# Causal attention with a gated Hadamard feed-forward: five reorderings around the meeting of two blocks

## The diff under test

Six edits. The third fold of the up and gate weights (number 2) runs behind the first chunk's keys instead of its queries. The last early up product is read from its bank in the second block and not in the first, and the bank is entered as held. In the round where scores first appear (number 5), the first scores use pair B, and the first tile pair A. The low part of the value weights is made on GpSimd instead of VectorE, its high part is copied earlier on ScalarE, and the second chunk's reciprocal roots come ahead of GpSimd's first down fold. The output weights' high and low parts are made in round 5 instead of round 4. The transfers of the late gates and inputs (`load_rest`) are issued in round 76 instead of 75.

```diff
 UG_PARTS = (2, 0, 3, 1)
-FOLDS = {(-1, 0): (0,), (-1, 1): (1,), (0, 0): (2,), (0, 2): (3,), (1, 1): (4,), (1, 2): (5,)}
+FOLDS = {(-1, 0): (0,), (-1, 1): (1,), (0, 1): (2,), (0, 2): (3,), (1, 1): (4,), (1, 2): (5,)}
 folds_at = lambda k, place: FOLDS.get((k, place), ())
...
+LAST_EARLY = jobs_in(LAST, PLACES - 1)[-1]
+holder[early_bank[LAST_EARLY]] = LAST_EARLY
+
...
     early = len(jobs) if now else len(jobs) // 2
-    for what, banks in zip(s0 + s1, (PAIR_A, PAIR_C, PAIR_A if scores_first(z) else PAIR_B, PAIR_B) if tiles
+
+    one, other = (PAIR_B, PAIR_A) if z == NR else (PAIR_A, PAIR_B)
+    for what, banks in zip(s0 + s1, (one, PAIR_C, one if scores_first(z) else other, other) if tiles
                            else (PAIR_A, PAIR_B, PAIR_A, PAIR_B)):
         pair_of[what] = banks
-    pair_of.update(zip(tiles, (PAIR_B, PAIR_B if scores_first(z) else PAIR_A, PAIR_C, PAIR_C) if now
+    pair_of.update(zip(tiles, (other, other if scores_first(z) else one, PAIR_C, PAIR_C) if now
                        else (PAIR_B, PAIR_C, PAIR_B, PAIR_C)))
...
         give(what, pair_of[what])
-    spare = [0, 1] if tiles else [4, KEPT] if z < NROUND - 1 else [KEPT, 4]
+    spare = list(one) if tiles else [4, KEPT] if z < NROUND - 1 else [KEPT, 4]
     ends_kept = kept_open or any(j[0] == 'down' for j in jobs)
...
         scale_ok, had_ok, d_fold = (sem('scale_ok'), sem('had_ok'), sem('d_fold'))
-        wq_hi, wq_ok = (sem('wq_hi'), sem('wq_ok'))
+        wq_hi, wq_ok, wv_ok = (sem('wq_hi'), sem('wq_ok'), sem('wv_ok'))
         prod, w_hi, w_lo = (sem('prod'), sem('w_hi'), sem('w_lo'))
...
                                pattern=[[-1, 2 * P]], channel_multiplier=1)
+            pool.wait_ge(wq_hi, 2)
+            pool.tensor_tensor(wqkv_lo[:, :, 2 * D:], wqkv[:, :, 2 * D:], wqkv_hi[:, :, 2 * D:].bitcast(F32),
+                               op=ALU.subtract).then_inc(wv_ok, 1)
+            rsqrt(1)
             fold_down(0)
-            rsqrt(1)
             ups = lambda k, place: [j for j in jobs_in(k, place) if j[0] == 'up']
...
                 folds(k, 2)
-                pe.wait_ge(wq_ok, 2)
+                pe.wait_ge(wv_ok, 1)
                 values(k)
...
             take_xh(0)
+            act.wait_ge(qkv_in[1], 16)
+            act.copy(wqkv_hi[:, :, 2 * D:], wqkv[:, :, 2 * D:]).then_inc(wq_hi, 1)
             for i in folds_at(-1, 1):
                 weights_high(i)
-            act.wait_ge(qkv_in[1], 16)
-            act.copy(wqkv_hi[:, :, 2 * D:], wqkv[:, :, 2 * D:]).then_inc(wq_hi, 1)
             ups = lambda k, place: [j for j in jobs_in(k, place) if j[0] == 'up']
...
                         gate_tanh(act, ps, sh, bank, *j[1:])
-                    elif j[0] == 'up':
+                    elif j[0] == 'up' and j != LAST_EARLY:
                         take_up(act, ps, sh, bank, *j[1:])
-                    elif ends_turn(j):
+                    elif j[0] == 'down' and ends_turn(j):
                         outer_tanh(act, ps, sh, bank, *j[1:3])
...
-            def weights_rest(part):
-                cols = slice(0, 2 * D) if part == 0 else slice(2 * D, 3 * D)
-                dve.wait_ge(wq_hi, part + 1)
-                dve.tensor_tensor(wqkv_lo[:, :, cols], wqkv[:, :, cols], wqkv_hi[:, :, cols].bitcast(F32),
+            def weights_rest():
+                dve.wait_ge(wq_hi, 1)
+                dve.tensor_tensor(wqkv_lo[:, :, 0:2 * D], wqkv[:, :, 0:2 * D], wqkv_hi[:, :, 0:2 * D].bitcast(F32),
                                   op=ALU.subtract).then_inc(wq_ok, 1)
...
             dve.tensor_tensor(sh.half_both[:, :], sh.half_gate[:, :], ws_ug[:, 0:IB], op=ALU.mult).then_inc(scales_ok, 1)
-            weights_rest(0)
+            weights_rest()
             for i in folds_at(-1, 0):
...
                 weights_low(i)
-            weights_rest(1)
             for k in range(NCHUNK):
...
                             store_gate(eng, scr, sh, n, o)
-                if z == LAST_FEATURES + 2:
+                if z == LAST_FEATURES + 3:
                     load_rest()
...
+            take_up(act, ps, sh, early_bank[LAST_EARLY], *LAST_EARLY[1:])
             for z in range(NROUND):
...
                     exponentials(now[0], now[1] + 1, 1)
-                if z == NR - 1:
+                if z == NR:
                     act.wait_ge(wo_in, 16)
...
                     job(j)
-                if z == NR - 1:
+                if z == NR:
                     dve.wait_ge(wo_high, 1)
```

## The computation

```python
xn = layernorm(x)                                  # x: 4 x 1024 x 256
Q, K, V = xn @ Wq.T, xn @ Wk.T, xn @ Wv.T          # 16 heads of 16, rotary on Q and K
pattern = softmax(mask(Qr @ Kr.T * 16 ** -0.5))    # causal
s = (pattern @ V) @ Wo.T
h = fwht(xn * SU_ug) / 64                          # Hadamard transform over 256
up, gate = h @ W_up.T * (ws_up * 64), h @ W_gate.T * (ws_gate * 64)
h = fwht(silu(gate) * up * SU_dp) / 64             # Hadamard transform over 1024
g = silu(h @ W_down.T * (Wscale_dp * 64))
out = x + s * g
```

## The kernel as it stood

| what | before |
|---|---|
| time, median of 3 runs | 811.64 us |
| the profiled execution | 810.57 us, span 808.8 us |
| TensorE (PE) busy | 788.3 us, 97% of the span, 5232 matmuls |
| VectorE (DVE) busy | 566.1 us, 70% |
| ScalarE (ACT) busy | 498.1 us, 62% |
| GpSimd (POOL) busy | 410.7 us, 51% |
| granted TensorE clock, mean | 0.999 |

### One profiled run, no edit

The page is one execution under the profiler, slowest core; times in us unless marked ns, Lnnn a source line. Parts: engine busy times, 40 slices in busy tenths (PEclk is TensorE's granted clock), DMA queues, the critical chain, the costliest instruction groups (busy, mean ns, idle before and its releaser), DMA issues. The chain is left out here.

```text
span 808.8 us, 14555 instructions
## 1 busy us (share of the span) xinstructions
PE 788.3 (97%) x5232; PEld 480.4 (59%) x5232; DVE 566.1 (70%) x1022; ACT 498.1 (62%) x686; POOL 410.7 (51%) x471
## 2 busy tenths in 40 slices
PE   9999999999999999999999999999999999999987
PEld 4678888888765455554555555555555555555544
DVE  5776545455687777777878777787777777777637
ACT  4566355463635777657677666677666677666472
POOL 3868678584643463321755433267462236745233
PEclk9999999999999999999999999999999999999999
DMA  9163444344441222333333452334344333445222
GB/s 320 72 198 104 157 156 157 105 138 148 171 115 47 54 79 71 88 107 94 107 115 108 110 170 93 94 107 131 120 108 145 97 103 95 130 126 166 74 83 73
DMA packets 61247, 95.71 MB, mean 118 GB/s; under 512 B 10552, under 2 KB 27640, under 8 KB 61176
## 3 DMA queue, kind: packets, MB, share of 16 engines
q1 hardware_dynamic: 59176, 92.42, 37.3%
q10 hardware_dynamic: 2000, 2.36, 0.9%
HBM read 57.54 MB, written 36.95 MB: 117 GB/s over the span
## 5 line engine op out<-in xcount | busy, mean ns | idle before, releaser
L1558 ACT ACTIVATE probs<-ps 128x1024 f32<-128x1024 f32 (+1 forms) x320 | 292.5, 938 | 98.9 <-PE ps L1385 96.8
L1679 DVE TENSOR_REDUCE mx<-ps 128x4 f32<-128x512 f32 (+1 forms) x192 | 215.7, 1133 | 60.4 <-PE ps L1362 39.3
L1243 POOL TENSOR_SCALAR_AFFINE_SELECT probs<-probs 128x256 f32<-128x256 f32 (+1 forms) x192 | 92.5, 485 | 258.1 <-ACT probs L1558 257.7
L1674 DVE CUSTOM_DVE_ANT_0 ps<-ps,tri 128x512 f32<-128x512 f32 (+1 forms) x256 | 154.3, 650 | 47.8 <-PE ps L1362 47.8
L1407 PE MATMUL ps<-probs,v_ones 128*32 128x512 f32 (+3 forms) x1584 | 157.0, 486 | 0.1
L1385 PE MATMUL ps<-q_s,k_s 64*128 64x512 f32 (+3 forms) x768 | 144.9, 402 | 7.0 <-DMA q_s<-shift 1.5
L1362 PE MATMUL ps<-k_s,q_s 48*128 48x512 f32 (+3 forms) x768 | 135.6, 383 | 3.9 <-DVE mx L1674 1.3
L1385 PEld LDWEIGHTS ps<-q_s,k_s 64*128 64x128 f32 x768 | 67.3, 184 | 110.5 <-issue 61.9
L1362 PEld LDWEIGHTS ps<-k_s,q_s 48*128 48x128 f32 x768 | 69.6, 185 | 63.1 <-ACT probs L1558 34.2
L393 POOL TENSOR_TENSOR a_sb<-a_sb,u_sb 128x512 f32<-128x512 f32 x64 | 83.3, 1308 | 45.2 <-ACT u_sb L366 23.0
L338 PE MATMUL ps<-xh,wug_hi 128*128 128x512 f32 x256 | 105.7, 413 | 0.4 <-DVE rot L890 0.4
(11 more groups left out here) (150 smaller groups left out, 1051.9 us busy)
## 6 DMA issues: line engine op xcount, KB each, us to landing
scr_qk<-kinds SPq DMA_DIRECT2D x64, 256.0 KB, 2.4
q_s<-scr_qk SPq DMA_DIRECT2D x64, 128.0 KB, 2.8
k_s<-scr_qk SPq DMA_DIRECT2D x64, 128.0 KB, 3.0
scr_heads<-o_raw SPq DMA_DIRECT2D x30, 256.0 KB, 2.1
scr_v<-v_st SPq DMA_DIRECT2D x16, 256.0 KB, 2.9
q_s<-scr_qk SPq DMA_DIRECT2D x64, 64.0 KB, 2.9
k_s<-scr_qk SPq DMA_DIRECT2D x64, 64.0 KB, 3.0
v_raw<-scr_v SPq DMA_DIRECT2D x16, 256.0 KB, 2.9
```

The source lines that it names most:

```text
L1243: pool.affine_select(out=part, in_=part, compare_op=ALU.is_ge, fill=0.0, base=0, pattern=pattern, channel_multiplier=-1).then_inc(cut, 1)
L1558: act.activation(probs[:, n % 2, p, :, 0:w], ps[:, bank:bank + 2, 0:w], ACT.Exp, scale=SCALE).then_inc(exp_ok, 1)
L1674: last = dve.tensor_tensor_reduce(part_of, part_of, sh.tri[:, CH - w:CH], 1.0, LOWEST, ALU.add, ALU.max, mx[:, v % 2, kind, h, i % TPC:i % ...
L1679: last = dve.tensor_reduce(out[:, :, pairs[0]:pairs[0] + n], ps[:, banks[0]:banks[0] + 2, 0:n * w].rearrange('p e (x k) -> p e x k', x=n), ...
```

## A guess before measuring

TensorE, busy 788.3 of 808.8 us, was taken as the bound. Terms of 1.1 + 0.6 + 0.7 + 1.0 = 3.4 us, cut to 3.1 for tile-read waits, came off 811.64 us: 808.5 us, between 805.6 and 811.4 us.

## Measured

The edit hardly moved the run time (-0.41%).

The kernel after takes 808.61 us (median of 8 runs, 807.94 to 809.4), against 811.16 us (median of 8) before. The ratio on record is 0.9959, with a 95% interval of 0.9946 to 0.9972. The two medians alone would give 0.9969; a larger set of 33 runs of the kernel before, timed with the experiments, has a median of 811.9 us, and against that one the ratio is 0.9959 as well.

The account below looks back on a forecast made before the run.

Parts of the forecast that it names:

- four terms: Whole kernel: first block 1.1, meeting 0.6, first scores 0.7 and late transfers 1.0 us, 3.4 us in sum, 3.1 taken.
- TensorE sets the pace: Whole kernel: TensorE is busy 788.3 of the 808.8 us span, so only its idle stretches can be won.
- The late transfers: Late rounds: a row load behind three large transfers costs 1.1 of 1.5 us; issuing them later wins 1.0 us.
- The first block: Second chunk's transposes: roots ahead of GpSimd's 5.15 us fold ready the rows some 4 us earlier, winning 1.1 us.
- The meeting: Between the blocks: TensorE waits 1.0 us behind ScalarE's 0.69 us copy; moving it behind the meeting wins 0.6 us.
- The first scores: First scores: waits of 0.8 us for banks and 0.6 us for exponentials; 0.7 of 1.4 us won.
- The strongest way to a slower kernel: Moved casts delay exponentials and tile reads 2 us, moved transfers delay head loads, new waits eat gains: 813.0 us; slower 0.06.

## Review

### Why the prediction was right, and where it missed

It said 808.5 us, between 805.6 and 811.4 us, with no difference over 0.5% as the likeliest; measured are 808.61 us, 2.55 us less than the 811.16 us of before by the medians, 3.3 us by the ratio 0.9959 (0.9946 to 0.9972), and 2.8 us between the executions whose mean granted clock was 0.999 or more (811.1 and 808.3 us). The main cause of the gain is that TensorE, which is busy 97% of the span, no longer waits in two places: about 1.2 us in the first block, where rows of the second chunk were late, and 1.0 us in round 75, where a small load was late. The meeting of the two blocks adds 0.3 us and the first scores 0.1 us. That is 2.6 us, where the prediction's four terms were 3.4 us, of which it took 3.1. That the time came out within 0.2 us of the forecast is in part luck: two of the four terms were too large, and what made up for them, some 0.5 us by the clock, was not in the prediction.

- **TensorE sets the pace, so only its waits can be won.** Right. The busy time stayed (788.3 and 789.4 us), and every stretch in which TensorE gained is one in which it had waited.
- **The late transfers: 1.0 us, by a row load that no longer stands behind three large transfers.** Right. The 100 us up to the scores that use that load took 99.31 us before and 98.29 after. With this edit alone the kernel took 810.16 us, ratio 0.9976 (0.9964 to 0.9987); with only this edit taken out of the kernel after, the wait came back as 1.85 us and the time was 809.64 us, 1.0 us more. The wait is not a fixed 1.1 us: in four traces with the old order it was 1.15, 1.18, 1.76 and 1.85 us.
- **The first block: 1.1 us, by roots ahead of a fold.** Right in mechanism: with the reciprocal roots ahead of GpSimd's fold the rows were started nearly 5 us earlier, and TensorE no longer waited for them. With the first block's edits alone the kernel took 810.35 us, ratio 0.998 (0.9967 to 0.9993); its three edits were not run one by one. Over several executions the size is right too: from the first queries to a down product at 137 us three traces with the old order take 121.5 us on average and four with the new one 120.3 us. The match is in part luck, as the wait that the prediction priced at 1.1 us was 1.15 us in the trace that it read and 0.5 us in the two others with the old order; short pauses around the moved fold make up the rest. Not foreseen was how VectorE and GpSimd meet. In the kernel after TensorE waits 1.0 us at 41.7 us (0.4 before) for VectorE to turn the queries: VectorE now comes to its last down fold at 32.4 us, while GpSimd rotates, and the fold takes 3.52 us for 2.35 us. With that fold left out but for 4 of 256 columns the wait was gone and TensorE reached the gate 1.0 us earlier. But the new order is not alone in this: in the two other traces with the old one a step of VectorE that takes 0.17 us alone took 2.35 and 1.95 us beside GpSimd's first fold, and TensorE waited 1.2 us for the turned queries. The Trainium skill's page "SBUF — State Buffer" states, under "Who interferes with whom", that a VectorE instruction with two inputs in SBUF contends with a GpSimd instruction that reads SBUF, that such contention is an exclusive lock, and that the order of issue decides who blocks. The trace agrees: the fold and the rotation are two such instructions, and even an addition and a subtraction on 16 columns took 1.49 us beside the rotation of 1.29 us.
- **The meeting: 0.6 us.** Half of it was left. TensorE's gap between its last matmul of the first block and its first of the second shrank by 0.62 us, from 1.43 to 0.81 us, as predicted, but the second tile needs the bank that the moved copy still reads and waits 0.37 us for it. With the copy moved alone 0.35 us were left 12 us later. The prediction took back 0.3 us in all, for tile reads of VectorE; this wait for ScalarE's copy was not among them.
- **The first scores: 0.7 of 1.4 us.** This is the step that missed most: 0.1 us was won. The scores did start 0.9 us earlier (26.44 for 27.33 us from a landmark in round 1), but 0.8 us were given back in the next 48 us. Two things took them. The first tile, which now has the pair with the late bank, waits 0.4 us, which the prediction had seen; as the old wait of 0.55 us for exponentials behind it has shrunk to 0.1 us, 0.3 us of the lead are gone 4 us after the first scores. And the output weights' casts of 0.69 and 0.42 us on VectorE now stand ahead of a tile read in a round where TensorE waits for it, 0.5 us. With the casts moved on to round 3 instead, that wait was gone and 0.5 us were won (47.95 for 48.44 us). The prediction named these casts and took off half of the sum for them and the tile together; they left 0.1 of the 1.4 us.
- **The strongest way to a slower kernel: casts that hold the round by 2 us, and moved transfers that delay the next head loads.** The casts held it by 0.5 us, and the head loads were issued 1.6 us earlier than before (747.10 for 748.67 us), with TensorE's lead: no delay.

The four traced terms make 2.6 us, and between the two profiled executions the last end products come 2.2 us earlier. Three things make up the difference. This pair of traces shows 0.6 of the first block's 1.2 us. The traced execution of after began its first queries 0.3 us late. And the tail of the traced execution of before was 0.55 us longer than that of after; with the transfers in their old place the tail was as short as any (59.28 us), so they are not its cause, and its cause stays open.

The clock gives a part of the timed median as well. In two of the four traces with the old pair for the first scores it fell to 1.2 GHz right behind their waits and cost about 1.3 and 1.5 us; in four traces with the new pair it did not. Over the timed runs the mean granted clock was 0.999 or more in 12 of 33 executions of before and in 6 of 8 of after. As those executions differ by 2.8 us where the ratio gives 3.3 us, an estimate of the clock's share, from these two differences, is 0.5 us. That the new pair causes it is not shown: with the casts in round 3, which keeps the new pair, the clock was that high in only 4 of 8 executions, so it falls elsewhere too.

### What to carry to other kernels

- A small load that the pacing engine waits for belongs ahead of large ones that nobody awaits soon: 4 KB behind 1.5 MB cost 1.2 to 1.9 us, and the order of issue alone removed it.
- Work that is moved off one wait should go to a round in which its engine idles. The same two casts took 0.5 us in a round with scores and nothing that a trace shows in a round with none.
- When the expected gain is a few tenths of a per cent, subtract the start times of the same instruction in two traces, stretch by stretch. It told 0.3 us apart where ten timed runs had intervals of 2 us. Do it in several executions of each kernel where the early waits vary: here one pair showed 0.6 us of a gain that seven traces put at 1.2 us.

### What the runs showed of the hardware that was not expected

- VectorE and GpSimd can stop each other for whole instructions: an addition on 128x4 in SBUF that takes 0.17 us alone took 1.34 us when it started with a GpSimd rotation of 1.31 us, and with the first block's edits alone a rotation took 2.26 us beside a VectorE fold. Not every VectorE instruction is held: a multiply that reads PSUM took 1.21 us beside GpSimd's fold of 4.74 us, as it does alone. An engine that gets ahead of its old schedule can meet the other one there and lose the lead.
- The granted clock can fall behind TensorE's short waits, and does so in some executions only: with TensorE busy 2.39 of 4 us at 252 to 256 us it stayed at 2.4 GHz in the kernel before and averaged 0.57 of that over the next 4 us with the first block's edits alone, where the 48 us behind the first scores took 1.3 us more.
